# Forward DFT over h in four 64x64 quarters, with x in 4 KB runs and a ring of three 2 MB tiles

## The edit

A tile now holds 8 channels (2 MB, two DMAs of 1 MB), and an image has 8 tiles. A partition holds four rows (4 KB in DRAM) of a channel; partitions 0 to 63 hold one channel and 64 to 127 the next. TensorE works on 64x64 quarters: row half by the channel's side, column half by the set, with four accumulating matmuls for each quarter. The two sides go to two PSUM banks, and VectorE transposes each. The ring has three tiles of 2 MB, and TensorE makes the sums over w after the first tile of an image. The last piece of the first weights (in the room of the third slot) waits for the last use of that slot. The first half of the last weights waits for the last sums over h, and only the second half for the last sums over w.

```diff
-CH = 4
-PAIR = CH // SETS
+PAIR = 2
+SIDES = 2
+RUN = 4
+HP = H // RUN
+CH = SETS * PAIR * SIDES
+SLOTS_A = 3
-TURNS = 4
+TURNS = 2
+TURN_A = 3
...
-        xs = [head[:, i, :] for i in range(NX)]
+        xs = [head[:, i:i + SETS, :] for i in (0, SETS, 4 * NX - SETS)]
...
+        def at_slot(b, t):
+
+            i, j = (0, 0) if isinstance(b, int) else b
+            n = A_TILES * j + t + (0 if isinstance(b, int) else A_TILES)
+            return (i * TURN_A + j + 1) if not isinstance(b, int) else 0, n % SLOTS_A, i * A_TILES + n // SLOTS_A
...
-        x_a = x.rearrange("b (g t c) (p r) w -> p b g t c (r w)", g=SETS, c=PAIR, r=2)
+        x_a = x.rearrange("b (g t c i) (p r) w -> (i p) b g t c (r w)", g=SETS, c=PAIR, i=SIDES, r=RUN)
...
             sp.wait_ge(a_sums, B * A_TILES)
-            sp.wait_ge(a_modes, B)
             for piece in range(PIECES):
+                if piece == PIECES // 2:
+                    sp.wait_ge(a_modes, B)
                 load_weights(sp, 1, 0, piece)
...
-                    x_t = xs[t % NX].rearrange("p (g c r w) -> p g c r w", g=SETS, c=PAIR, r=2)
-                    for r in range(2):
-                        for g in range(SETS):
-                            mm = pe.matmul(ps_tile[t % TURNS][g * NF:(g + 1) * NF, :], dft_h[:, r, :], x_t[:, g, :, r, :],
-                                           start=(r == 0), stop=(r == 1))
+                    pe.sem_inc(a_begun, 1)
+                    x_t = xs[slot].rearrange("p g (c r w) -> p g c r w", c=PAIR, r=RUN)
+                    for r in range(RUN):
+                        for i in range(SIDES):
+                            side = slice(i * HP, (i + 1) * HP)
+                            for g in range(SETS):
+                                mm = pe.matmul(ps_tile[t % TURNS * SIDES + i][g * NF:(g + 1) * NF, :], dft_h[side, r, :],
+                                               x_t[side, g, :, r, :], start=(r == 0), stop=(r == RUN - 1))
                     mm.then_inc(a_sums, 1)
...
-            with pe.Fori(1, B) as b:
-                sums_over_h(b, range(2))
-                sums_over_w(b - 1)
-                sums_over_h(b, range(2, A_TILES))
+            with pe.Fori(0, (B - 1) // TURN_A) as i:
+                for j in range(TURN_A):
+                    sums_over_h((i, j), range(1))
+                    sums_over_w(at_slot((i, j), 0)[0] - 1)
+                    sums_over_h((i, j), range(1, A_TILES))
...
+                if piece == PIECES - 1:
+                    act.wait_ge(a_sums, B * A_TILES // SLOTS_A * SLOTS_A)
                 for half in range(2):
                     load_weights(act, 0, half, piece)
-            act.wait_ge(a_modes, B)
+            act.wait_ge(a_sums, B * A_TILES)
             for piece in range(PIECES):
+                if piece == PIECES // 2:
+                    act.wait_ge(a_modes, B)
                 load_weights(act, 1, 1, piece)
...
-                    dst = sums[:, :, :, t * PAIR:(t + 1) * PAIR].rearrange("p k w c -> p c w k")
-                    src = ps_tile[t % TURNS].rearrange("p (c w j) -> p c w j", c=PAIR, w=WB)
-                    nc.vector.transpose(dst, src).then_inc(a_turned, 1)
+                    for i in range(SIDES):
+                        first = t * PAIR * SIDES + i
+                        dst = sums[:, :, :, first:first + SIDES * (PAIR - 1) + 1:SIDES].rearrange("p k w c -> p c w k")
+                        src = ps_tile[t % TURNS * SIDES + i].rearrange("p (c w j) -> p c w j", c=PAIR, w=WB)
+                        nc.vector.transpose(dst, src).then_inc(a_turned, 1)
```

More of the change, by code:

```diff
@@ L69 @@
 PHASES = 5
+TURN_A = 3
 HC = C // JJ
 CONST_COLS = {
-    "dft_h": 2 * NF, "dft_w": WB * 64, "idft_h": 256, "idft_w": 256, "group": P,
+    "dft_h": RUN * NF, "dft_w": WB * 64, "idft_h": 256, "idft_w": 256, "group": P,
     "dup": P, "same_half": P, "ident": P, "sign": 1, "neg_half": 1,
@@ L96, in constants @@
     k = np.arange(KH)
-    dft_h = np.zeros((P, 2, NF))
-    for r in range(2):
-        angle = 2 * np.pi * ((2 * p + r)[:, None] * k[None, :] % H) / H
+    dft_h = np.zeros((P, RUN, NF))
+    for r in range(RUN):
+        angle = 2 * np.pi * ((RUN * (p % HP) + r)[:, None] * k[None, :] % H) / H
         dft_h[:, r, :KH] = np.cos(angle)
@@ L164, in fno_layer @@
         early = ExitStack()
-        dft_h = sb("dft_h", [P, 2, NF], stack=early)
+        dft_h = sb("dft_h", [P, RUN, NF], stack=early)
         dft_w = sb("dft_w", [P, WB, 64], stack=early)
@@ L212, in fno_layer @@
         setup_done = sem("setup_done")
-        x_in = [sem(f"x_in{i}") for i in range(NX)]
+        x_in = [sem(f"x_in{i}") for i in range(SLOTS_A)]
         ring_in = [sem(f"ring_in{i}") for i in range(RING)]
@@ L290, in load_tile @@
             def load_tile(b, t):
-                dst = xs[t % NX].rearrange("p (g c n) -> p g c n", g=SETS, c=PAIR)
+                b, slot, _ = at_slot(b, t)
+                dst = xs[slot].rearrange("p g (c n) -> p g c n", c=PAIR)
                 for g in range(SETS):
                     src = x_a[:, bass.ds(b, 1), g, t].rearrange("p a c n -> p (a c) n")
-                    sp.dma_start(dst[:, g], src).then_inc(x_in[t % NX], 16)
-            for t in range(NX):
+                    sp.dma_start(dst[:, g], src).then_inc(x_in[slot], 16)
+            for t in range(SLOTS_A):
                 load_tile(0, t)
@@ L313, in load_image @@
                 for t in range(first, A_TILES):
-                    sp.wait_ge(a_sums, b * A_TILES + t - NX + 1)
+                    sp.wait_ge(a_sums, at_slot(b, 0)[0] * A_TILES + t - SLOTS_A + 1)
                     load_tile(b, t)
-            load_image(0, NX)
-            with sp.Fori(1, B) as b:
-                load_image(b, 0)
+            load_image(0, SLOTS_A)
+            with sp.Fori(0, (B - 1) // TURN_A) as i:
+                for j in range(TURN_A):
+                    load_image((i, j), 0)
             def load(b, t):
@@ L414, in _, with sums_over_h @@
         def _(pe):
-            def sums_over_h(b, tiles):
+            def sums_over_h(image, tiles):
                 for t in tiles:
-                    pe.wait_ge(x_in[t % NX], (b * (A_TILES // NX) + t // NX + 1) * 16 * SETS)
+                    b, slot, uses = at_slot(image, t)
+                    pe.wait_ge(x_in[slot], (uses + 1) * 16 * SETS)
                     if not at_start(b * A_TILES + t - TURNS + 1):
-                        pe.wait_ge(a_turned, b * A_TILES + t - TURNS + 1)
-                    x_t = xs[t % NX].rearrange("p (g c r w) -> p g c r w", g=SETS, c=PAIR, r=2)
-                    for r in range(2):
-                        for g in range(SETS):
-                            mm = pe.matmul(ps_tile[t % TURNS][g * NF:(g + 1) * NF, :], dft_h[:, r, :], x_t[:, g, :, r, :],
-                                           start=(r == 0), stop=(r == 1))
+                        pe.wait_ge(a_turned, (b * A_TILES + t - TURNS + 1) * SIDES)
+                    pe.sem_inc(a_begun, 1)
+                    x_t = xs[slot].rearrange("p g (c r w) -> p g c r w", c=PAIR, r=RUN)
+                    for r in range(RUN):
+                        for i in range(SIDES):
[3 more added lines that the diff above has]
+                                               x_t[side, g, :, r, :], start=(r == 0), stop=(r == RUN - 1))
                     mm.then_inc(a_sums, 1)
             def sums_over_w(b):
-                pe.wait_ge(a_turned, (b + 1) * A_TILES)
+                pe.wait_ge(a_turned, (b + 1) * A_TILES * SIDES)
                 if not at_start(b):
@@ L442, in _ @@
             pe.wait_ge(dft_in, 16)
-            sums_over_h(0, range(NX))
+            sums_over_h(0, range(TURNS))
             pe.wait_ge(const_in, 16 * n_const)
@@ L448, in _ @@
             pe.matmul(ps_main[:, 1, 0:3], dup[0:C, :], prm, start=True, stop=True).then_inc(setup_mm, 1)
-            sums_over_h(0, range(NX, A_TILES))
+            sums_over_h(0, range(TURNS, A_TILES))
             pe.wait_ge(setup_done, 5)
-            with pe.Fori(1, B) as b:
-                sums_over_h(b, range(2))
-                sums_over_w(b - 1)
-                sums_over_h(b, range(2, A_TILES))
+            with pe.Fori(0, (B - 1) // TURN_A) as i:
+                for j in range(TURN_A):
+                    sums_over_h((i, j), range(1))
+                    sums_over_w(at_slot((i, j), 0)[0] - 1)
+                    sums_over_h((i, j), range(1, A_TILES))
             sums_over_w(B - 1)
@@ L655, in turn_back @@
                         nc.vector.transpose(cols[half, k0:k1, :], src).then_inc(a_cols, 1)
-            turn(0, range(NX))
+            turn(0, range(TURNS))
             dve.wait_ge(const_in, 16 * n_const)
@@ L664, in _ @@
             nc.vector.tensor_tensor(mix[:], prod, ident, ALU.add).then_inc(setup_done, 3)
-            turn(0, range(NX, A_TILES))
+            turn(0, range(TURNS, A_TILES))
             with dve.Fori(1, B) as b:
-                turn(b, range(2))
+                turn(b, range(1))
```

(2 more changed lines are left out.)

## The computation

```
x_ft = rfft2(x, axes=(-2, -1))
top = einsum('bixy,ioxy->boxy', x_ft[:, :, :MX, :MY], w1)       # w1 = w1_re + 1j * w1_im
bot = einsum('bixy,ioxy->boxy', x_ft[:, :, H - MX:, :MY], w2)
out_ft = zeros; out_ft[:, :, :MX, :MY] = top; out_ft[:, :, H - MX:, :MY] = bot
x_spec = irfft2(out_ft, s=(H, W), axes=(-2, -1))
x_loc = einsum('oi,bixy->boxy', conv_w, x) + conv_b[None, :, None, None]
h = gelu(x_spec + x_loc + x, approximate=False)
out = group_norm(h) * gn_w + gn_b                                # 2 channels in a group
```

## Baseline

| | before |
|---|---|
| time, median of 3 runs (lowest to highest) | 2439.45 us (2435.06 to 2441.61) |
| profiled execution: its time, its span | 2425.77 us, 2424.0 us |
| PE busy | 1997.5 us (82%) |
| DVE busy | 1712.8 us (71%) |
| ACT busy | 1036.1 us (43%) |
| POOL busy | 665.2 us (27%) |
| DMA, whole span | 837.07 MB, 345 GB/s |
| granted TensorE clock, mean | 0.941 of full speed |
| chain that ended last, by engine | DMA 38%, PE 29%, DVE 17%, issue 8% |

### Its profile

The page is one execution under the profiler, slowest core; times in us unless marked ns, Lnnn a source line. Parts: engine busy times, 40 slices in busy tenths (PEclk is TensorE's granted clock), DMA queues, the critical chain, the costliest instruction groups (busy, mean ns, idle before and its releaser), DMA issues.

```text
span 2424.0 us, 30915 instructions
## 1 busy us (share of the span) xinstructions
PE 1997.5 (82%) x9796; PEld 1035.4 (43%) x9796; DVE 1712.8 (71%) x2276; ACT 1036.1 (43%) x1285; POOL 665.2 (27%) x306
## 2 busy tenths in 40 slices
PE   6877786776876559999999889898898889998991
PEld 1322232222322445555555555455555555555550
DVE  2333333333342347899999989999899898999995
ACT  0121111211121346556566555565565555665650
POOL 0000000000000024344445434345444443444440
PEclk9999998998998879999999999899999999999996
DMA  9999999999999892699999999899999999999998
GB/s 362 332 346 348 363 343 327 359 361 332 350 359 328 210 328 119 257 352 355 390 361 378 374 352 358 316 406 367 352 380 356 335 370 373 373 372 365 360 407 338
DMA packets 230854, 837.07 MB, mean 345 GB/s; under 512 B 19792, under 2 KB 28880, under 8 KB 164176
## 3 DMA queue, kind: packets, MB, share of 16 engines
q1 hardware_dynamic: 229776, 823.03, 90.9%
q10 hardware_dynamic: 960, 12.58, 2.3%
HBM read 562.91 MB, written 272.63 MB: 345 GB/s over the span
## 4 chain that ended last, share of the span: by engine, by line
DMA 38%; PE 29%; DVE 17%; issue 8%; SPq 3%; ACT 3%; POOL 2%; DVEq 0%; POOLq 0%; ACTq 0%
DMA head<-in_x 19%; DMA out<-head 13%; PE ps_main L520 10%; DVE stats L713 7%; PE ps_slice L424 6%; PE ps_main L438 5%; DVE row_modes L687 4%; DVE head L691 4%; DMA out<-tail 3%; PE ps_extra L424 3%; PE ps_main L524 3%; ACT row_modes L604 2%; DMA head<-in_L_conv_w_re 2%; PE ps_slice L491 1%; POOL row_modes L776 1%
## 5 line engine op out<-in xcount | busy, mean ns | idle before, releaser
L520 PE MATMUL ps_main<-head,mix 128*128 128x512 f32 x1664 | 899.0, 622 | 69.9 <-DMA head<-in_x 39.3
L524 PE MATMUL ps_main<-idft_w,row_modes 128*128 128x256 f32 x2048 | 845.6, 495 | 0.0
L616 ACT ACTIVATE head<-ps_main,params 128x1024 f32<-128x1024 f32 x416 | 459.9, 1115 | 418.9 <-PE ps_main L524 416.8
L524 PEld LDWEIGHTS ps_main<-idft_w,row_modes 128*128 128x128 f32 x2048 | 399.7, 195 | 518.3 <-issue 518.3
L772 POOL CAST row_modes<-row_modes 32x2048 fp32r<-32x2048 f32 x128 | 263.3, 2057 | 1132.9 <-ACT row_modes L604 1113.6
L713 DVE BATCH_NORM_STATS2 stats<-head 128x6 f32<-128x512 f32 x832 | 512.7, 680 | 32.2 <-ACT head L616 32.1
L776 POOL CAST row_modes<-row_modes 32x2048 fp32r<-32x2048 f32 x128 | 345.1, 2696 | 369.0 <-DVE row_modes L687 364.7
L644 DVE STREAM_TRANSPOSE head<-ps_slice 128x512 f32<-128x512 f32 x128 | 132.9, 1055 | 368.5 <-PE ps_slice L424 189.4
L687 DVE TENSOR_TENSOR row_modes<-ps_slice,row_modes 32x512 fp32r<-32x512 f32 x512 | 352.7, 689 | 25.6 <-ACT row_modes L604 9.4
L424 PE MATMUL ps_slice<-head,dft_h 128*64 128x512 f32 x1024 | 254.0, 623 | 132.2 <-DMA head<-in_x 131.0
L604 ACT CAST row_modes<-ps_slice 32x512 fp32r<-32x512 f32 x512 | 310.3, 606 | 102.3 <-PE ps_slice L491 92.9
(11 more groups left out here) (46 smaller groups left out, 801.1 us busy)
## 6 DMA issues: line engine op xcount, KB each, us to landing
head<-in_x SPq DMA_DIRECT2D x512, 512.0 KB, 7.3
head<-in_x SPq DMA_DIRECT2D x208, 1024.0 KB, 8.3
out<-head SPq DMA_DIRECT2D x208, 1024.0 KB, 9.5
tail<-in_x SPq DMA_DIRECT2D x48, 1024.0 KB, 8.9
out<-tail SPq DMA_DIRECT2D x48, 1024.0 KB, 9.5
head<-in_L_conv_w_im ACTq DMA_DIRECT2D x8, 1024.0 KB, 16.4
modes<-mixed_modes SPq DMA_DIRECT2D x128, 64.0 KB, 3.7
head<-in_L_conv_w_re ACTq DMA_DIRECT2D x4, 1024.0 KB, 11.3
```

The source lines that it names most:

```text
L520: pe.matmul(bank, mix[:], ring[r][:, o:o + BANK], start=True, stop=True, skip_group_check=True)
L524: mm = pe.matmul(bank[:, a * W:(a + 1) * W], rows[sl % 2][:, row, :], idft_w[:], start=False, stop=True, skip_group_check=True)
L616: nc.scalar.activation(ring[r][:, o:o + GRP], ps_main[:, 2 * (g % 2):2 * (g % 2) + 2, :].rearrange("p a n -> p (a n)"), ACT.Gelu, bias=par ...
```

## Forecast, written ahead of the run

Bound by x loads up to 803.87 us; 80 us from the images plus 5 at the handover make 85, less 3 for a larger first tile's wait: 2357 us, between 2328 and 2392.

## Measured

The edit saved 1.6% of the run time.

The kernel takes 1.6% less time, half of the gain that was forecast: 2396.77 us (median of 18 runs, 2382.76 to 2429.16) against 2438.44 us (18 runs, 2422.23 to 2459.93). The ratio is 0.9838, with a 95% interval of 0.9811 to 0.9865, so about 40 us were gained. That is clear of the noise, but less than the 2% from which a kernel counts as faster; the forecast had given faster a chance of 0.94 and the same 0.02. The ratio leaves out runs that lie more than 1.5% above the fastest of their kernel. The profiled execution took 2392.26 us, its span is 2390.4 us.

The account below looks back on a forecast made before the run.

Parts of the forecast that it names:

- 80 us in the first stage: Reading x for the DFT over h: each image falls from 47.1 to about 42 us, 5 us times 16.
- The rate of 4 KB pieces: Loads of x: 4 KB pieces run at about 410 GB/s instead of 387, taking time per piece as linear.
- The gap shrinks to 0 to 2 us: Loads around each image's sums over w: three tiles on their way, 15.4 us of loading, nearly cover TensorE's work.
- forecast of 40.9 us an image: First stage: loading time of one image, with 4 KB pieces at about 410 GB/s.
- The handover: Last weights: half issued ahead of 7.57 us of sums, worth about 9 us, partly taken back; 5 us in the sum.
- TensorE as four quarters: Sums over h in the first stage: at most 3.6 us per 2 MB tile, less if the four quarters overlap.
- strongest case for a slower kernel: First stage: TensorE's clock falls to 0.5, loads run dry about 9 us an image, kernel near 2460 us; slower 0.04.

## Afterwards

### Why the forecast got the direction and missed the size

The main cause of the measured gain is the size of the DMA pieces: 4 KB pieces of x ran at 409 GB/s where 2 KB pieces had run at 387. With the pieces put back to 2 KB (and the DMAs to 512 KB), all else as in the change, the kernel took 2434.5 us, about the time of the kernel before (2438.3 us). The other parts of the change came to nothing together: in that trace the first stage was 13.9 us longer than before the change, and the handover of the weights 9.4 us shorter. The forecast of 2357 us counted on 80 us in the first stage, 16 images at 5 us; the trace shows 22.8 us there. The loads still ran dry once an image, so an undisturbed one gained 2.8 us (47.1 to 44.3); there are 15 such periods, as the sums over w start only after the first image; and TensorE's longer loop stalled at its turns. So about 42 us less 19 us were left.

- **The rate of 4 KB pieces** was forecast at about 410 GB/s, from 387 at 2 KB and 425 at 8 KB. It was 409. This step was right.
- **"The gap shrinks to 0 to 2 us"** is the step that failed. The gap is the time in each image for which the loads stop, because TensorE is busy with the sums over w and frees no tile; it had been 3.7 us and shrank only to 3.2. The step set 15.4 us of loading, three tiles, against TensorE's 7.5 us and two tiles of 3.6 us, 14.7 us in sum. The times of TensorE were right (7.3 + 3.7 + 3.4 = 14.4 us between taking up one tile and freeing the next). The cover was not: TensorE took up the first tile at 247.5 us, yet the three tiles behind it had passed by about 260.3 us, 12.8 us later and not 15.4. So TensorE saw a tile only some 2.6 us after its bytes had gone by (15.4 - 12.8, worked out and not read). And from the freed tile at 261.95 us to loads at 381 GB/s at 264 us another 2 us went by. 14.4 + 2 - 12.8 = 3.6 us; the trace shows 3.2 us lost in an undisturbed image. Two changes show that this was the cause. With half of the sums over w left out the image fell from 44.3 to 40.8 us and the kernel to 2341 us. With a fourth tile, all work in place, it fell to 41.1 us and the kernel to 2333 us, its loads at 410 GB/s without a hole. So the forecast of 40.9 us an image was right for loads that never stop, and they did stop. The Trainium skill, "DMA: Bandwidth & Descriptors", section "Anatomy of one DMA — SWDGE (gpsimd) path", gives a DMA issued by GpSimd a fixed cost of about 2.0 us, most of it the wait until the last byte is confirmed. The loads here are issued by SyncE, and the trace has more for them: about 2.6 us at one end and 2 us at the other.
- **The turn of the loop** was not in the forecast, a term put at nothing without a reason. The change lets TensorE's loop body hold three images, because three tiles and eight tiles an image repeat only then: 1,920 matmuls and weight loads instead of 384. At each of four turns TensorE stood still with nothing to wait for, 17.4 us in sum, and these images took 48 to 50 us (one that also took weights, 59 us). With TensorE's loop alone written out, the kernel took 2377.6 us instead of 2396.8, and its last sums over w started 18.6 us earlier. During the longest stop, from 334.4 to 339.8 us, two blocks of code of 16 KB were loaded; from 100 to 700 us the changed kernel loaded 40 such blocks and the kernel before none. The Trainium skill, "Runtime: NRT & Kernel Launch", section "Instruction fetch mechanics", says that a taken branch whose target is no longer in the window of loaded instructions forces a fetch before the engine goes on; the trace agrees, with a stop of up to 5.4 us at the turns of the long body and none at those of the short one or in the loop written out.
- **The handover**, where half of the last weights now go out before the last sums over w, was forecast at 5 us net. In the trace the weights followed the start of those sums 9.8 us sooner, and the last stage 8.1 us sooner (86.4 us instead of 94.5). With their old order put back it followed 9.9 us later again. The timed medians (2396.9 against 2396.8 us) could not tell the two apart: the last stage, which no change touches, took between 1521 and 1544 us in the traces. What the handover is worth in the whole kernel stays open.
- **TensorE as four quarters** was forecast to cost at most what the two halves did: 2 MB took 3.66 us, and as two tiles of 1 MB in two halves 2 x 1.94 = 3.9 us (15.50 us for 8 tiles). No gain of the kernel hangs on it. The forecast's strongest case for a slower kernel, a granted clock of 0.5 in every image, did not come: the clock was 1.00 through the undisturbed images. Only behind longer stops was it lower and were tiles slower, as the 5.98 us behind the stop of 5.36 us, with a clock of 0.61 from 339 to 346 us.

The sum in the trace: 22.8 us in the first stage and 8.1 us from there to the last stage make the 30.9 us by which it started earlier; the span fell by 33.6 us. The medians fell by 41.7 us, as the profiled execution of the kernel before (2425.77 us) lay further below its median than that of the change (2392.26 us).

### What to carry to other kernels

Cover for a consumer's long burst is counted from when the last bytes pass, not from when the consumer sees the tile: take off the landing and the restart (here 4.6 us in all) before setting a ring's bytes against the burst; here a hole of 3 us stayed in every period, more than the 1.9 us that the faster pieces gave. A ring whose length does not divide the tiles of an iteration forces a longer loop body, and the stop at its turn belongs in the sum; a ring of four took away the hole, and as four divides the eight tiles of an image, it would allow the short body, which was not tried. When pieces get larger, read the rate off stretches in which the loads do not stop, and treat the stops as a term of their own.

### What the runs showed of the hardware

- Loads of x by size of the contiguous piece, in stretches without a stop: 2 KB 387 GB/s, 4 KB 409 to 410 GB/s, 8 KB 425 GB/s. The same 4 KB runs in DRAM, written to two places of 2 KB in DMAs of 512 KB, ran at 387 GB/s. The DMA engines were busy all the time at each size (share 1.00 to 1.05), so the pieces themselves took longer per byte.
- The weights, 16 KB in a row but on half of the partitions in each DMA, moved at only 224 to 232 GB/s with the DMA engines 99% to 103% busy. Why they are slower than 8 KB pieces on all partitions was not tried.
- A loop body of 384 matmuls and weight loads turned without a visible stop on TensorE; one of 1,920 stopped four times, 17.4 us in sum, with two blocks of code loaded within one of the stops; written out without a loop it still loaded code, 33 blocks from 100 to 700 us, and never stopped for it.
- A 64x64 quarter and a 128x64 half stream alike: 32 matmuls on quarters took 3.66 us for 2 MB, 8 on halves 1.94 us for 1 MB, so four quarters working at once did per microsecond what two halves did.
